# Two-layer graph network on one chip: another y piece in fp32r, earlier transposes of x, a three-part last tile, and new instruction orders

**Profiler page.** One profiled execution on the slowest core, in us unless ns is written; L12 is line 12 of the kernel. 1 busy time (PEld: TensorE's weight loads), 2 busy tenths in 40 slices (PEclk: granted clock), 3 DMA queues, 4 the chain that ended last, 5 costly groups with the idle time before them and its releaser, 6 DMA issues.

```text
span 75.8 us, 1565 instructions; the slowest of 8 cores (74.7 to 75.8 us)
## 1 busy us (share of the span) xinstructions
PE 69.4 (92%) x566; PEld 55.8 (74%) x566; DVE 51.0 (67%) x157; ACT 35.1 (46%) x83; POOL 25.7 (34%) x46
## 2 busy tenths in 40 slices
PE   4999999999999999999999999999999999999300
PEld 3748878988888965867868587768698888899200
DVE  0033256996399999998986868263019999579850
ACT  6137723995975792869684454325220211020110
POOL 5000210029986999989794602200000000000000
PEclk9999999999999999999999999999999999999997
DMA  0998999999999400000000000000000000323011
GB/s 0 182 241 237 318 309 337 316 329 357 281 320 346 160 13 9 4 4 0 0 0 0 0 9 0 0 0 0 0 0 0 9 0 0 162 115 138 0 69 69
DMA packets 2742, 8.21 MB, mean 108 GB/s; under 512 B 304, under 2 KB 560, under 8 KB 2608
## 3 DMA queue, kind: packets, MB, share of 16 engines
q1 hardware_dynamic: 2736, 8.13, 34.7%
HBM read 7.08 MB, written 1.05 MB: 107 GB/s over the span
## 4 chain that ended last, share of the span: by engine, by line
PE 86%; DMA 6%; DVE 2%; issue 1%; SPq 1%; ACT 0%; DVEq 0%
PE agg_ps L292 8%; PE agg_ps L303 8%; PE agg_ps L298 8%; DMA xt_in<-xt 6%; PE agg_ps L323 6%; PE agg_ps L322 6%; PE agg_ps L321 6%; PE uz_ps L223 5%; PE agg_ps L275 5%; PE uz_ps L366 5%; PE uz_ps L373 5%; PE uz_ps L367 5%; PE tr_ps L223 3%; PE sum_ps L323 2%; PE sum_ps L321 2%; PE tr_ps L354 2%
## 5 line engine op out<-in xcount | busy, mean ns | idle before, releaser
L512 ACT ACTIVATE std<-moments,eps 128x1 f32<-128x1 f32 x16 | 4.7, 291 | 16.3 <-DVE moments L630 16.3
L603 DVE SCALAR_TENSOR_TENSOR adj_l<-adj_in,scale,adj_h 128x1024 f16<-128x1024 f32 x8 | 10.2, 1280 | 2.3 <-POOL adj_h L180 1.8
L180 POOL TENSOR_SCALAR adj_h<-adj_in,scale 128x1024 f16<-128x1024 f32 x8 | 8.9, 1117 | 7.3 <-DVE scale L588 7.2
L322 PE MATMUL agg_ps<-z_l,adj_h 128*128 128x256 f16 x40 | 10.9, 273 | 0.0
L321 PE MATMUL agg_ps<-z_h,adj_h 128*128 128x256 f16 x40 | 10.9, 273 | 0.0
L323 PE MATMUL agg_ps<-z_h,adj_l 128*128 128x256 f16 x40 | 10.9, 272 | 0.0
L472 ACT ACTIVATE adj_l<-adj_in 128x1024 bf16<-128x1024 f32 x8 | 8.4, 1045 | 0.0
L191 POOL TENSOR_SCALAR x<-pre,less_mean,rstd 128x256 f32<-128x256 f32 x8 | 5.3, 668 | 6.5 <-DVE rstd L638 6.5
L303 PE MATMUL agg_ps<-y_h,adj_l 128*128 128x257 f16 x56 | 7.4, 273 | 0.0
L292 PE MATMUL agg_ps<-y_h,adj_h 128*128 128x257 f16 x56 | 7.4, 273 | 0.0
L298 PE MATMUL agg_ps<-y_l,adj_h 128*128 128x256 f16 x56 | 7.3, 272 | 0.0
(11 more groups left out here) (127 smaller groups left out, 154.9 us busy)
## 6 DMA issues: line engine op xcount, KB each, us to landing
adj_in<-adjt SPq DMA_DIRECT2D x8, 512.0 KB, 11.2
xt_in<-xt SPq DMA_DIRECT2D x4, 256.0 KB, 5.6
x_in<-x SPq DMA_DIRECT2D x1, 1024.0 KB, 15.5
w_in<-w SPq DMA_DIRECT2D x1, 512.0 KB, 11.7
out<-res SPq DMA_DIRECT2D x1, 512.0 KB, 2.7
k_in<-k SPq DMA_DIRECT2D x1, 256.0 KB, 4.2
out<-res SPq DMA_DIRECT2D x1, 256.0 KB, 2.4
out<-res SPq DMA_DIRECT2D x2, 128.0 KB, 1.9
```

The lines of the kernel that those rows point to most:

```text
L180: nc.gpsimd.tensor_scalar(adj_h[:, i], adj_in[:, i], col(scale, i), 1.0, ALU.mult, ALU.mult).then_inc(adjh_ready, 1)
L322: nc.tensor.matmul(bank[:, 0:F], adj_block(adj_h, i, k), z_l[:, k], start=False, stop=False)
L603: nc.vector.scalar_tensor_tensor(adj_l[:, i], adj_in[:, i], col(scale, i), adj_h[:, i], ALU.mult, ALU.subtract).then_inc(adjl_ready, 1)
```

**Old kernel.**

| what | value |
|---|---|
| time, median of 3 runs | 77.8 us (77.47 to 77.98) |
| profiled execution, its own time | 77.64 us |
| profiled execution, span of its slowest core | 75.8 us (cores 74.7 to 75.8) |
| PE busy | 69.4 us, 92% of the span, 566 matmuls |
| DVE / ACT / POOL busy | 51.0 / 35.1 / 25.7 us |
| chain that ended last, by engine | PE 86%, DMA 6%, DVE 2%, issue 1%, SPq 1% |

**Computes.**

```python
# layer 0: adj @ x @ kernel, relu, rows of x that are all zero are masked out
t = einsum('bnm,bmf->bnf', a, x)
out = relu(einsum('bnf,fd->bnd', t, kernel)) * (any x != 0 in the row)
x = layernorm(x + out)
# layer 1: mean over neighbours, concatenated with x, times W
deg = sum(adj, axis=-1)
agg = einsum('bij,bjf->bif', adj, x) / max(deg, 1e-6)
out = relu(einsum('bnf,of->bno', concatenate([x, agg]), W))
x = layernorm(x + out)
```

**Modification.**

- The third piece of y, too, is made by fp32r matmuls (SPLIT from 3 to 2); POOL rounds one more piece and DVE subtracts one more.
- The two transposes of x for row tiles 0 and 1 move from behind row tile 1's aggregation to between the first two y pieces. Their result lies in `agg_ps[2]`, the PSUM bank that row tile 2's aggregation writes, so that this aggregation waits for both readers.
- The last row tile of layer 1 is done in parts of 128, 64 and 64 columns.
- v and pre1 have one buffer for each row tile, not two in turn.
- Products of one row tile are cut into pieces (`first`, `end`), and the orders of PE, DVE, ACT and POOL are written out anew.

```diff
+    PARTS = [(0, F // 2), (F // 2, 3 * F // 4), (3 * F // 4, F)]
-        SPLIT = 3
+        SPLIT = 2
-        u, v, pre1, res = sb("u", [P, T, F]), sb("v", [P, 2, F]), sb("pre1", [P, 2, F]), sb("res", [P, T, F])
+        u, v, pre1, res = sb("u", [P, T, F]), sb("v", [P, T, F]), sb("pre1", [P, T, F]), sb("res", [P, T, F])
-        k_ps, y_sum_ps, mask_ps = agg_ps[0], agg_ps[1], agg_ps[2]
+        k_ps, y_sum_ps = agg_ps[0], agg_ps[1]
+        mask_ps = y_sum_ps[:, 8:8 + T]
+        x_ps = agg_ps[2][:].rearrange("p (t f) -> p t f", t=PER)
...
+            def high_y_high(i, first, end):
+                if first == 0:
+                    pe.wait_ge(adjh_ready, i)
+                    if i == 1:
+                        pe.wait_ge(masked_ready, 1)
+                        pe.wait_ge(kept0_ready, 1)
+                    if i == 2:
+                        pe.wait_ge(pre0_first, 1)
+                        pe.wait_ge(xup_ready, 1)
...
             def transpose_x(i):
-                pe.wait_ge(yl_ready, 3 + i)
+                pe.wait_ge(xt_loaded[i // PER], 16)
+                pe.wait_ge(ident_ready, 1)
...
# PE, start
+            project_y(0, 0)
+            top_across()
+            project_y(0, 1)
             transpose_x(0)
             transpose_x(1)
+            project_y(1, 0)
+            project_y(1, 1)
+            top_everywhere()
+            project_y_heads(2, 0)
+            project_y_rests(2, 0)
+            sum_x(0)
+            sum_x(1)
+            project_y_heads(2, 1)
...
+            aggregate_plain(4, 8)
+            high_y_high(1, 0, 8)
+            sum_magnitudes(2)
+            high_y_low(1, 0, 6)
+            sum_magnitudes(3)
+            high_y_low(1, 6, 8)
+            low_y_high(1, 0, 8)
+            high_y_high(2, 0, 8)
+            high_y_low(2, 0, 4)
+            high_y_high(3, 0, 4)
+            high_y_low(2, 4, 8)
...
# PE, end
+            aggregate1(6, 0, 8)
+            aggregate1_last(0)
+            aggregate1_last(1)
+            aggregate1_last(2)
...
# ACT
             abs_adj(2)
+            abs_adj(3)
+            x_scaled(1)
             relu_first()
-            abs_adj(3)
             abs_w()
-            x_scaled(1)
...
# DVE
             def add_x_first():
                 dve.wait_ge(xtr_done, 1)
                 dve.wait_ge(rel0_ready, 1)
-                nc.vector.tensor_tensor(pre0[:, 0], rel0[:], tr_ps[0][:, 0:F], ALU.add).then_inc(pre0_first, 1)
+                dve.wait_ge(xup_ready, 1)
+                nc.vector.tensor_tensor(pre0[:, 0], rel0[:], x_ps[:, 0], ALU.add).then_inc(pre0_first, 1)
...
# DVE, end
+            divide(6)
+            inverse_root(1, 5)
+            norm1(5)
+            residual(6)
+            divide_part(0)
+            sums(1, 6)
+            residual_part(0)
+            variance(1, 6)
+            divide_part(1)
+            sums_part(0)
+            divide_part(2)
+            residual_part(1)
+            residual_part(2)
+            sums_part(1)
+            sums_part(2)
+            inverse_root(1, 6)
+            variance(1, 7)
+            norm1(6)
+            inverse_root(1, 7)
+            norm1(7)
```

More of the change, by code:

```diff
@@ L32, in graph_layers @@
     assert T == 8 and PER == 2 and FT == 2
+    PARTS = [(0, F // 2), (F // 2, 3 * F // 4), (3 * F // 4, F)]
+    SUMS = [1, 2, 3, T, 4, 5, 6, 7, 0]
+    BEFORE = {c: b for b, c in zip(SUMS, SUMS[1:])}
     OF_W, COLUMNS = T, T + 1
@@ L100, in y_pair, with part @@
             return y_banks[p][:].rearrange("p (t f) -> p t f", t=PER)
-        def half(h):
-            return slice(h * F // 2, (h + 1) * F // 2)
+        def part(h):
+            return slice(*PARTS[h])
         def last_bank(h):
@@ L199, in _ @@
             units(1)
+            epsilon(1)
             adj_high(2)
+            adj_high(3)
             units(2)
-            adj_high(3)
+            epsilon(2)
             norm0(0)
             units(3)
+            epsilon(3)
+            adj_high(4)
             norm0(1)
-            adj_high(4)
             units(4)
+            epsilon(4)
+            adj_high(5)
             norm0(2)
[L209 to L212, removed]
@@ L213, in _, with project_y @@
-            adj_high(0)
-            norm0(T - 2)
-            norm0(T - 1)
+            units(5)
+            epsilon(5)
+            adj_high(6)
+            norm0(3)
+            units(6)
+            adj_high(7)
+            norm0(4)
+            adj_high(0)
+            units(7)
+            epsilon(6)
+            epsilon(7)
+            norm0(5)
+            norm0(6)
+            norm0(7)
         @block.tensor
         def _(pe):
-            def project_y(p):
+            def project_y(p, t):
@@ L220, in project_y @@
                 pe.wait_ge(xt_loaded[p], 16)
[L221 to L228, removed]
+                if p == 0:
+                    pe.wait_ge(k_loaded, 16)
@@ L229, in project_y_split, with project_y_heads @@
+                for k in range(FT):
+                    last = nc.tensor.matmul(y_pair(p)[:, t], xt_in[:, p, k, t * P:(t + 1) * P], k_in[:, k],
+                                            start=(k == 0), stop=(k == FT - 1))
+                if t == PER - 1:
+                    last.then_inc(y_done, 1)
+            def project_y_heads(p, t):
+                q, at = p - SPLIT, slice(t * P, (t + 1) * P)
                 pe.wait_ge(xr_ready, q + 1)
@@ L231, in project_y_split, with project_y_rests @@
                     pe.wait_ge(kr_ready, 1)
+                for k in range(FT):
+                    nc.tensor.matmul(y_pair(p)[:, t], xt_r[:, q, k, at], k_r[:, k], start=(k == 0), stop=False)
+                if q == 0:
                     pe.wait_ge(krest_ready, 1)
[L233 to L243, removed]
+                for k in range(FT):
+                    nc.tensor.matmul(y_pair(p)[:, t], xt_r[:, q, k, at], k_rest[:, k], start=False, stop=False)
+            def project_y_rests(p, t):
+                q, at = p - SPLIT, slice(t * P, (t + 1) * P)
+                pe.wait_ge(xrest_ready, q + 1)
+                for k in range(FT):
+                    last = nc.tensor.matmul(y_pair(p)[:, t], xt_rest[:, q, k, at], k_r[:, k], start=False, stop=(k == FT - 1))
+                if t == PER - 1:
+                    last.then_inc(y_done, 1)
             def sum_rows(i):
                 pe.wait_ge(abs_ready, i // PER + 1)
+                if i == 0:
+                    pe.wait_ge(ys_ready, 1)
                 for k in range(FT):
-                    last = nc.tensor.matmul(mask_ps[:, i:i + 1], xt_abs[:, i // PER, k, i % PER * P:(i % PER + 1) * P], ones[:, 0:1],
+                    last = nc.tensor.matmul(col(mask_ps, i), xt_abs[:, i // PER, k, i % PER * P:(i % PER + 1) * P], ones[:, 0:1],
                                             start=(k == 0), stop=(k == FT - 1))
@@ L277, in aggregate_plain @@
                     last.then_inc(agg0_done, 1)
[L279 to L289, removed]
+            def high_y_high(i, first, end):
[7 more added lines that the diff above has]
+                        pe.wait_ge(xup_ready, 1)
+                    if i == 3:
+                        pe.wait_ge(rel0_ready, 1)
+                        pe.wait_ge(deg_kept_ready, 1)
+                    if i > 3:
+                        pe.wait_ge(pre0_ready, i - 3)
+                        pe.wait_ge(deg_kept_ready, i - 2)
+                for k in range(first, end):
                     if i == 1 and k % PER == 0:
@@ L292, in high_y_high, with high_y_low @@
                     nc.tensor.matmul(agg_ps[i % 3][:, 0:F + 1], adj_block(adj_h, i, k), y_h[:, k, 0:F + 1], start=(k == 0), stop=False)
-            def high_y_low(i):
-                for k in range(T):
+            def high_y_low(i, first, end):
+                for k in range(first, end):
                     if i == 1 and k % PER == 0:
@@ L298, in high_y_low, with low_y_high, aggregate1 @@
                     nc.tensor.matmul(agg_ps[i % 3][:, 0:F], adj_block(adj_h, i, k), y_l[:, k], start=False, stop=False)
-            def low_y_high(i):
-                pe.wait_ge(adjl_ready, i)
-                for k in range(T):
+            def low_y_high(i, first, end):
+                if first == 0:
+                    pe.wait_ge(adjl_ready, i)
+                for k in range(first, end):
                     last = nc.tensor.matmul(agg_ps[i % 3][:, 0:F + 1], adj_block(adj_l, i, k), y_h[:, k, 0:F + 1],
                                             start=False, stop=(k == T - 1))
-                last.then_inc(agg0_done, 1)
-            def aggregate1(i, first=0, end=T):
+                if end == T:
+                    last.then_inc(agg0_done, 1)
+            def aggregate1(i, first, end):
                 bank = agg1_ps[i % LATE]
                 if first == 0:
+                    pe.wait_ge(adjl_ready, i if i else T)
                     if i == 0:
-                        pe.wait_ge(adjl_ready, T)
                         pe.wait_ge(scale_ready[0], 1)
```

(365 more changed lines are left out.)

216 lines of the change are left out of this document (91 added, 125 removed).

**Effect.** Run time went down by 1.0%.

| what | before | after |
|---|---|---|
| time, median of four runs (range) | 77.75 us (77.47 to 77.98) | 76.9 us (76.81 to 77.19) |
| ratio | | 0.990, 95% interval 0.9877 to 0.9922 |
| span by core in the profiled execution | 74.7 to 75.8 us | 74.4 to 75.2 us |
| PE matmuls, busy | 566, 69.4 us | 594, 69.5 us |
| POOL busy | 25.7 us | 28.5 us |

The kernel is 0.85 us faster by the medians, 0.61 to 0.96 us by the interval.

What follows compares the result with a forecast made beforehand. PE was taken to bound the kernel from first y product to last aggregation. fp32r saves 0.29 us, tail and small parts about even: 0.3 us less, plus a little for DVE's smoother end, 77.45 us, within 76.8 to 78.1 us.

Steps and rivals of the forecast that it cites:

- Faster, by fp32r: Third y piece on PE: twelve fp32r matmuls, 1.44 us, replace eight fp32 ones, 1.73 us; 0.29 us less.
- Tail and small parts come out about even: Last tile: small parts lose some 0.1 us; shorter vector steps gain about 0.2 us, about half given back.
- the second part's work: Tail: DVE's new order puts it and one root of tile 6 among the last steps, giving back about half.
- The transposes of x: Moved on PE, which was busy at both places; gain near zero.
- The way to a slower end: Tile 2's aggregation waits for tile 0's sum with x; PE stands about 1 us, 78.4 us; over 1% slower 0.16.

**Why the prediction was right in direction and short in size.**

**What made it faster.** At equal clock (a core's late rise to full clock taken out) the traces account for 0.70 us of the 0.85 us measured: 0.35 us behind the last store, 0.25 us of PE's work, 0.16 us of the tail behind the last matmul, less 0.06 us for a last store that took 2.14 us instead of 2.08 us. The forecast was 77.45 us, 0.35 us less than before, from PE's work and a little of the tail. Measured were 76.9 us against 77.75 us. That this still lies in the stated range of 76.8 to 78.1 us, near its low end, is in part luck: the largest part of the gain came from a place where the prediction did not look.

**Faster, by fp32r: right.** The forecast had 0.29 us from making the third y piece with twelve fp32r matmuls of 0.12 us instead of eight fp32 ones, 1.73 us in all. With that piece alone put back to fp32, the first scaled aggregation began 0.26 us later at equal clock. Each side of that sum was longer than its term, but by the same: on one core the first half of the piece took 1.06 us in fp32 and 0.91 us in fp32r, where the terms make 0.87 and 0.72 us.

**Main cause of what was missed: 0.35 us behind the last store, which no step of the change aims at.** The prediction ended its sum at the last result and took the rest as it was. Behind the last store GpSimd frees the other engines, and in the kernel before its two last instructions stood 0.43 us apart, after the change 0.08 us, on all cores. What decides it is the number of instructions on GpSimd ahead of them. Seven small memsets on GpSimd added to the kernel before, with nothing else changed, brought 0.08 us, and a ratio of 0.9917 (0.9873 to 0.9961) at a clock of 0.83; moving eight memsets off GpSimd in the changed kernel, with one put in their place, brought 0.41 us back under the new orders. So the largest single part of the gain is a by-product: the change has seven recorded instructions more on GpSimd (a rounding and six waits), and it is their number that counts there, not what they do.

Why the number matters is not shown. A code load of 8,192 bytes that came after the end in the kernel before came at 39.8 us with the seven memsets, and moved back with the instructions taken away. A step into the next block of GpSimd's code fits all of this, but the step itself is no record in a trace, and the load begins only 0.7 to 0.8 us behind the two instructions, so that they do not wait for it.

**"Tail and small parts come out about even": wrong by 0.1 us.** The 24 extra matmuls were forecast at 0.1 us and cost some 0.06 us: those of 64 columns start 0.03 us apart. The tail was forecast to give half of its 0.2 us back to the second part's work; it kept 0.16 us. With halves put back, the last result came 2.50 us after the last matmul, as before the change, and 2.34 us with three parts. The step that failed is that the second part's work would add up: an operation on 64 columns starts before the one ahead of it is done (two of them took 0.27 us, one on 128 columns 0.30 us), so work of the second part fills waits between the third part's steps. These 0.1 us rest on the traces; no time shows them.

**The transposes of x: right for the slowest core, not for all.** They were forecast to gain near zero. On the core that ended last PE was busy at both places, and they took 0.44 us instead of 0.50 us. On two other cores of the kernel before, where TensorE's clock rose at 5.0 us (core 3) and 4.3 us (core 6), PE stood still until the second piece of x had landed, as the chain of core 3 has it (start us, us, what):

```profile
1.65 6.02 DMA xt_in<-xt
7.67 0.04 issue
7.71 1.99 PE uz_ps L223 x8
```

There the way to the first scaled aggregation was 12.32 and 12.50 us at equal clock, against 11.71 to 11.79 us on the other six. After the change the transposes stand in that place, and no wait of PE for x is left in the profile. These two cores, with spans of 75.6 and 75.1 us, did not set the time; the slowest, of 75.8 us, was one whose clock rose at 6.5 us.

**The way to a slower end did not happen.** It was that PE, some 0.8 us ahead by then, would stand about 1 us at row tile 2's aggregation for row tile 0's sum with x. The timeline of the slowest core after:

```profile
18.91 0.45 ACT L604 ACTIVATE x_up<-agg_ps,up 128x256 f32<-128x256 f32 x1
19.27 0.46 ACT L594 ACTIVATE rel<-agg_ps,kept 128x256 f32<-128x256 f32 x1
...
19.81 0.42 DVE L792 TENSOR_TENSOR pre<-rel,agg_ps 128x256 f32<-128x256 f32 x1 [0.38 <-ACT rel L594]
```

The sum was done at 20.23 us, and the timeline has PE's first matmul of that aggregation at 20.91 us, 0.68 us later. PE was also far less ahead than assumed. The chain before, slowest core:

```profile
20.75 0.50 PE tr_ps L342 x4
21.25 0.90 PE agg_ps L292 x8
```

The transposes of x (L342) stood ahead of this aggregation before the change and stand ahead of it after, so moving them puts PE no further ahead there. From the first y matmul to this aggregation it is 0.2 us less at equal clock (14.76 against 14.96 us, median of the cores).

**What stays open.** The 0.70 us of the traces lies inside the measured 0.61 to 0.96 us. What of the rest is a real difference and what is the spread of the clock's rise over the executions is not known.

**What to carry to other kernels.**

Where the engine that bounds a kernel is busy throughout, as PE was here, look for what a change gains in the work that it removes and in what it shortens behind the last matmul; both can be read from the rows. Follow the end to the very last record, past the last store: here 0.35 us lay there, and seven small instructions on one engine, whatever they did, won or lost it. When cores start at different clocks, compare stage by stage and core by core, not span by span.

**What the hardware showed unexpectedly.**

- The closing semaphore step of GpSimd took 0.43 us with 65 recorded GpSimd instructions in the kernel before and 0.41 us with as many in the changed kernel, and 0.08 us with 72 or 81, nearly the same on all eight cores of a kernel. In the two kernels with the long step a code load of 8,192 bytes began 0.69 to 0.82 us behind it, on every core. The vector engine lost 0.21 us in the middle of its tail when it had eight instructions more at its start.
- The traces show code loads of 16,384 bytes (q8) and 8,192 bytes (q14) during the run. The Trainium skill, page "Runtime: NRT & Kernel Launch", section "Instruction fetch mechanics", tells of blocks of 16 KiB that each engine fetches ahead, at a cost that is mostly hidden. Here loads of half that size came as well; and if the step of 0.35 us is such a crossing, which is not shown, it was not hidden. The measurement decides.
- Independent vector operations on 64 columns, each recorded with some 0.2 us, start 0.13 to 0.14 us apart: two of pre took 0.27 us in the chain, two of last_stats 0.26 us.
